# Layer 0's routing and base weights as two products of 324 columns, and x stores ahead of the key loads

### What does this kernel compute?

```python
# layer 0: base weights, routing, low-rank experts
base = jnp.einsum('btd,od->bto', x, W)                    # W 512 x 512
logits = jnp.einsum('btd,ed->bte', x, Wr) + bias          # Wr 8 x 512
topw, topi = jax.lax.top_k(logits, 2)
gates = sum(one_hot(topi) * softmax(topw)[..., None])     # 8 gates
h = jnp.einsum('btd,erd->bter', x, A)                     # A 8 x 16 x 512
x = x + base + 2.0 * jnp.einsum('bter,bte,eor->bto', h, gates, B)
# layer 1: x = x + x @ W1.T + 0.5 * (x @ A1[id]) @ B1.T
# layer 2: attention over 512 cached keys and 128 new ones, 32 query and 8 key heads
q, k, v = rope(rmsnorm(x @ Wq.T)), rope(rmsnorm(x @ Wk.T)), x @ Wv.T
# ... scores, softmax, values, output weights
# layer 3: x = x + x @ W3.T + b + 2.0 * (x @ A3[slot]) @ B3[slot]
```

### Which lines change?

The weights of layer 0 are laid out as 648 columns for each chunk of the contraction: 136 of routing, then 512 of base. From batch 1 on these are two products of 324 columns (`route` does the first, with 188 base columns in it, `times_w0` the second). The base no longer shares a bank with the low-rank product: VectorE adds the base in two operations (`add_base`), and the low-rank product goes to MB, with an addition of its own. MB is also the bank of layer 2's first key and value projection, which brings new waits. The gating of the next batch goes ahead of VectorE's copies of the low-rank and of the transposed results. On SyncE's queue the store of x of batch 4 and the load of X for the second step go ahead of the first loads of keys, values and masks. Two short orders in the last steps change as well. Helpers that only rename operands are left out of the diff.

```diff
...
@@ -265,7 +265,19 @@
     flat_tabs = tabs[:, :, :, :].rearrange("p b n d -> p (b n d)")
     part_raw = [Wraw[:, 0:KC * AR]] + [flat_tabs[:, i * DM:(i + 1) * DM] for i in range(2 * KC)]
     part_n = [KC * AR] + [DM] * (2 * KC)
-    part_hi_lo = [(WH[:, WG + a:WG + a + n], WL[:, WG + a:WG + a + n]) for a, n in zip(part_at, part_n)]
+    MIX = AR + DM
+    BELOW = MIX // 2 - AR
+
+    def part_hi_lo(i):
+
+        if i == 0:
+            return [t[:, WG:WG + KC * MIX].rearrange("p (c n) -> p c n", c=KC)[:, :, 0:AR] for t in (WH, WL)]
+        at = WG + (i - 1) * MIX + AR if i <= KC else WG + part_at[i]
+        return [t[:, at:at + DM] for t in (WH, WL)]
+
+    def part_of(i):
+        return part_raw[i].rearrange("p (c n) -> p c n", c=KC) if i == 0 else part_raw[i]
+
     piece_raw = [flat_tabs[:, i * WPIECE:(i + 1) * WPIECE] for i in range(6)] + [Wraw[:, :]] * 2
     flat_vh = [VH[:, 0:KC, :], VL[:, 0:KC, :]]
     B0_parts = [t.rearrange("p a b -> p (a b)") for t in flat_vh]
@@ -275,7 +287,16 @@
     x1 = [QTP[:, 1, part, :] for part in range(2)]
     H = [(OH[:, u * NH:(u + 1) * NH], OL[:, u * NH:(u + 1) * NH]) for u in range(2)]
     low1 = [(OH[:, u * T:(u + 1) * T], OL[:, u * T:(u + 1) * T]) for u in range(2, 4)]
-    route_banks, base_banks = [t[:, 0:AR] for t in SP[::-1]], [t[:, DM:2 * DM] for t in SP[::-1]]
+    route_banks, mix_banks = [t[:, 0:AR] for t in SP[::-1]], [t[:, 0:MIX // 2] for t in SP[::-1]]
+    whole = slice(0, DM)
+    two_parts = slice(0, BELOW), slice(BELOW, DM)
+
+    def base_parts(k):
+
+        t = SP[1 - k % 2]
+        if k == 0:
+            return ((t[:, DM:2 * DM], whole),)
+        return tuple(zip((t[:, AR:MIX // 2], t[:, DM:DM + MIX // 2]), two_parts))
     h_bank, xT_bank, y_bank = PP[0][:, 0:T], PP[1][:, :], MA[:, :]
     select1 = v["select"][:, 0, :]
 
@@ -497,14 +518,6 @@
                     for s in range(2 * k - 2, 2 * k):
                         if 0 < k < 5:
                             store_chunk(Step(0, s))
-                    if k == 4:
-                        load_kT(Step(0, 0))
-                        load_kT(Step(0, 1))
-                        load_v(Step(0, 0))
-                        sp.wait_ge(mask_stored, 16)
-                        load_mask(Step(0, 0))
-                        load_mask(Step(0, 1))
-                        store_chunk(Step(0, NCH))
                     store_x(k)
                     if k == 0:
                         load_rows(4)
@@ -514,6 +527,14 @@
                         load_first_piece(7)
                     if k in (3, 4):
                         load_x(Step(0, k - 3))
+                    if k == 4:
+                        load_kT(Step(0, 0))
+                        load_kT(Step(0, 1))
+                        load_v(Step(0, 0))
+                        sp.wait_ge(mask_stored, 16)
+                        load_mask(Step(0, 0))
+                        load_mask(Step(0, 1))
+                        store_chunk(Step(0, NCH))
                 load_x(Step(0, 2))
                 store_chunk(Step(0, NCH + 1))
                 sp.wait_ge(w_split, 1)
...
@@ -989,12 +1010,12 @@
                     high_x(k + 2)
                 if k == 7:
                     q_squares(Step(0, 0))
+                if k + 1 < B:
+                    second_weight(k + 1)
                 if k > 0:
                     high_low(k - 1)
                 if k > 1:
                     high_yT(k - 2)
-                if k + 1 < B:
-                    second_weight(k + 1)
                 if k == 3:
                     act.wait_ge(angles, 1)
                     act.activation(sinv, red, ACT.Sin).then_inc(sines, 1)
...
@@ -1319,10 +1340,17 @@
                 dve.wait_ge(hT_high, k + 1)
                 dve.tensor_tensor(H[k % 2][1], h_bank, f32(H[k % 2][0]), ALU.subtract).then_inc(hT_split, 1)
 
+            def add_base(k):
+                dve.wait_ge(base_done, k + 1)
+                dve.wait_ge(rows_in[row_of[k]], 16)
+                for bank, some in base_parts(k):
+                    last = dve.tensor_tensor(row(k)[:, some], bank, row(k)[:, some], ALU.add)
+                last.then_inc(base_added, 1)
+
             def add(k):
                 dve.wait_ge(lora_done, k + 1)
-                dve.wait_ge(rows_in[row_of[k]], 16)
-                dve.tensor_tensor(row(k), base_banks[k % 2], row(k), ALU.add).then_inc(added, 1)
+                dve.wait_ge(base_added, k + 1)
+                dve.tensor_tensor(row(k), MB[:, :], row(k), ALU.add).then_inc(added, 1)
 
             def low_x1(k):
                 dve.wait_ge(x1_high, k + 1)
@@ -1347,16 +1375,17 @@
                     low_x1(k - 1)
                 if k + 1 < B:
                     choose(k + 1)
+                add_base(k)
                 if k + 2 < B:
                     low_x(k + 2)
                 if k == 7:
                     q_rope_mults(Step(0, 0))
+                if k + 1 < B:
+                    gate(k + 1)
                 if k > 0:
                     low_low(k - 1)
                 if k > 1:
                     low_yT(k - 2)
-                if k + 1 < B:
-                    gate(k + 1)
                 if k == 7:
                     kT(Step(0, 0))
                 add(k)
@@ -1445,6 +1474,7 @@
                 else:
                     pe.wait_ge(first_split, NPIECE // 2 + 1)
                     pe.wait_ge(x_loaded[j.half], 16)
+                    pe.wait_ge(added, B - 1)
                 for c in range(KC):
                     last = matmul3(pe, kv_bank, x_of(j, c), weights(j, W_KV + c * 2 * D, 2 * D), c == 0, c == KC - 1)
                 last.then_inc(kv_proj, 1)
@@ -1462,6 +1492,8 @@
             def kn_transpose(j):
                 pe.wait_ge(k_ready, j.n + 1)
                 pe.wait_ge(kv_read, j.n + 1)
+                if j.fixed and j.n == 0:
+                    pe.wait_ge(added, B)
                 if j.at(-3).exists:
                     pe.wait_ge(o_added, j.n - 2)
                 pe.transpose(kv_bank[:, 0:T], knew[:, :], ident[:, :]).then_inc(knT_done, 1)
@@ -1618,15 +1650,16 @@
                 last_transpose(0)
                 score(now, 1)
                 p_transpose(last, 2)
-                last_transpose(1)
                 score(now, 2)
                 o_project(before, 0)
                 p_transpose(last, 3)
                 pv(last, 0)
+                last_transpose(1)
+                o_project(before, 1)
                 score(now, 3)
+                o_project(before, 2)
+                o_project(before, 3)
                 last_times_a(0)
-                for h in range(1, REP):
-                    o_project(before, h)
                 p_transpose(last, 4)
                 for t in range(1, KT):
                     pv(last, t)
@@ -1664,27 +1697,27 @@
             def parts_of(pair, c):
                 return [t[:, c * T:(c + 1) * T] for t in pair]
 
+            def mixed(c, a, b):
+                return [t[:, WG + c * MIX + a:WG + c * MIX + b] for t in (WH, WL)]
+
             def route(k):
                 pe.wait_ge(x_split, k + 1)
                 if k == 0:
                     pe.wait_ge(part_split, 1)
                 ge(pe, gated, k - 1)
+                ge(pe, base_added, k - 1)
+                n = MIX // 2 if k else AR
                 for c in range(KC):
-                    at = WG + W_AR + c * AR
-                    last = matmul3(pe, route_banks[k % 2], parts_of(x0[k % 2], c), (WH[:, at:at + AR], WL[:, at:at + AR]), c == 0,
+                    last = matmul3(pe, mix_banks[k % 2][:, 0:n], parts_of(x0[k % 2], c), mixed(c, 0, n), c == 0,
                                    c == KC - 1)
                 last.then_inc(routed, 1)
 
             def times_w0(k, chunks):
-                if chunks[0] == 0:
-                    pe.wait_ge(x_split, k + 1)
-                    ge(pe, added, k - 1)
                 for c in chunks:
                     if k == 0:
                         pe.wait_ge(part_split, 2 + c)
-                    at = WG + W_BASE0 + c * DM
-                    last = matmul3(pe, base_banks[k % 2], parts_of(x0[k % 2], c), (WH[:, at:at + DM], WL[:, at:at + DM]), c == 0,
-                                   False)
+                    last = matmul3(pe, base_parts(k)[-1][0], parts_of(x0[k % 2], c),
+                                   mixed(c, MIX // 2 if k else AR, MIX), c == 0, c == KC - 1)
                 if chunks[-1] == KC - 1:
                     last.then_inc(base_done, 1)
 
@@ -1697,7 +1730,11 @@
                 pe.wait_ge(hT_split, k + 1)
                 if k == 0:
                     pe.wait_ge(b_split, 1)
-                matmul3(pe, base_banks[k % 2], H[k % 2], B0_parts, False, True).then_inc(lora_done, 1)
+                ge(pe, added, k)
+                if k == B - 1:
+                    pe.wait_ge(k_mults, 1)
+                    pe.wait_ge(kv_read, 1)
+                matmul3(pe, MB[:, :], H[k % 2], B0_parts, True, True).then_inc(lora_done, 1)
 
```

(16 more changed lines are left out.)

### What did one profiled run look like?

How to read it: one execution, slowest core, us unless ns; L and a number is a source line. 1 busy time by engine, 2 the same in 40 slices (tenths; PEclk the granted TensorE clock), 3 DMA queues, 4 the chain that set the end, 5 groups by cost and what they waited for, 6 DMA issues and landing times.

```text
span 1229.7 us, 28247 instructions
## 1 busy us (share of the span) xinstructions
PE 1209.4 (98%) x7132; PEld 1055.8 (86%) x7132; DVE 898.9 (73%) x2225; ACT 748.9 (61%) x2012; POOL 734.7 (60%) x904
## 2 busy tenths in 40 slices
PE   8998999999999999999999999999999999999998
PEld 6876888888888888888888888888888888888787
DVE  5574877777777777777777777777777777777743
ACT  3524666666666666666666666666667666666631
POOL 4884656666666666666666666666666666663421
PEclk9999999999999999999999999999999999999999
DMA  6678755445555545555445555455555545552101
GB/s 208 226 268 255 210 165 149 140 145 164 155 163 148 145 145 158 156 162 153 143 143 159 158 160 156 142 144 155 160 158 149 149 143 156 164 154 61 40 17 53
DMA packets 235709, 186.77 MB, mean 152 GB/s; under 512 B 142362, under 2 KB 185122, under 8 KB 235682
## 3 DMA queue, kind: packets, MB, share of 16 engines
q1 hardware_dynamic: 225026, 148.68, 41.9%
q0 software_dynamic: 10080, 36.70, 8.7%
q10 hardware_dynamic: 576, 1.05, 0.2%
HBM read 143.39 MB, written 43.00 MB: 152 GB/s over the span
## 4 chain that ended last, share of the span: by engine, by line
PE 89%; POOL 3%; DMA 3%; SPq 1%; DVE 1%; issue 1%; ACT 0%; ACTq 0%; POOLq 0%; DVEq 0%
PE SP L77 12%; PE SP L78 12%; PE SP L79 12%; PE PP L1497 11%; PE MB L77 7%; PE MB L79 7%; PE MB L78 7%; PE MA L77 6%; PE MA L79 6%; PE MA L78 6%; PE SP L1459 2%; POOL WL L161 1%; DMA chunk<-in_kv_chunks,chunk_rows 1%; DMA v_pages<-chunk 1%; DMA KR<-in_kv_chunks,chunk_rows 1%
## 5 line engine op out<-in xcount | busy, mean ns | idle before, releaser
L839 ACT ACTIVATE PH<-PP 128x512 fp32r<-128x512 f32 x320 | 190.3, 596 | 241.8 <-PE MA L79 175.9
L602 POOL TENSOR_SCALAR S<-S,rinv 128x640 f32<-128x640 f32 x256 | 204.5, 799 | 201.2 <-DVE rinv L1126 200.4
L1111 DVE CUSTOM_DVE_ANT_0 S<-SP,mask 128x640 f32<-128x640 f32 x256 | 209.6, 819 | 76.8 <-PE SP L79 69.1
L1130 DVE TENSOR_TENSOR PL<-PP,PH 128x512 fp32r<-128x512 f32 x320 | 218.6, 683 | 38.7 <-ACT PH L839 35.7
L828 ACT ACTIVATE S<-S,nbias,rstd 128x640 f32<-128x640 f32 x256 | 234.7, 917 | 9.1 <-DVE nbias L1120 9.0
L1497 PEld LDWEIGHTS PP<-ident,S 128*128 128x128 f32 x1280 | 155.9, 141 | 35.5 <-DVE PL L1130 0.8
L1497 PE MATMUL PP<-ident,S 128*128 128x128 f32 x1280 | 181.3, 272 | 0.6 <-DVE PL L1130 0.6
L77 PE MATMUL SP<-KTP,QTP 128*128 128x320 f32 x512 | 170.0, 332 | 1.1 <-DVE QTP L1097 0.6
L78 PE MATMUL SP<-KTP,QTP 128*128 128x320 f32 x512 | 158.4, 309 | 0.0
L79 PE MATMUL SP<-KTP,QTP 128*128 128x320 f32 x512 | 158.0, 309 | 0.0
L77 PE MATMUL MA<-PH,VH 128*128 128x512 f32 x320 | 141.7, 443 | 0.4 <-DVE PL L1130 0.3
(11 more groups left out here) (211 smaller groups left out, 2938.4 us busy)
## 6 DMA issues: line engine op xcount, KB each, us to landing
X<-x_parts SPq DMA_DIRECT2D x64, 512.0 KB, 4.2
Wraw<-in_W SPq DMA_DIRECT2D x63, 320.0 KB, 3.3
kT_pages<-chunk SPq DMA_DIRECT2D x66, 256.0 KB, 2.5
v_pages<-chunk SPq DMA_DIRECT2D x66, 256.0 KB, 2.8
KR<-kT_pages SPq DMA_DIRECT2D x64, 256.0 KB, 4.9
VR<-v_pages SPq DMA_DIRECT2D x64, 256.0 KB, 2.9
mask<-mask_rows SPq DMA_DIRECT2D x64, 128.0 KB, 3.2
x_parts<-KTP SPq DMA_DIRECT2D x12, 256.0 KB, 3.2
```

Source lines behind the costliest of these rows:

```text
L602: pool.tensor_scalar(S[:, j.half, h, :], S[:, j.half, h, :], rinv[:, j.half, h:h + 1], 1.0, ALU.mult, ALU.mult).then_inc(probs, 1)
L839: act.activation(P_parts(t)[0], pT_banks[t % 2], ACT.Copy).then_inc(p_high, 1)
L1111: dve.tensor_tensor_reduce(out=halves(S[:, j.half, h, :]), in0=halves(score_bank)[:, :, 0:NK // 2], in1=halves(mask[:, j.half, :]), scale=1.0,
L1130: dve.tensor_tensor(P_parts(t)[1], pT_banks[t % 2], f32(P_parts(t)[0]), ALU.subtract).then_inc(p_split, 1)
```

### How long did it take before?

| | |
|---|---|
| median of 3 runs | 1232.7 us (1227.83 to 1234.89) |
| the profiled execution's own time | 1231.31 us |
| its span | 1229.7 us |
| TensorE busy (PE) | 1209.4 us, 98% |
| VectorE, ScalarE, GpSimd busy | 898.9, 748.9, 734.7 us |
| mean granted clock | 0.995 |
| 90 to 105 us: PE busy of 15 us, DMA share | 10.56 us, 0.89 |
| 105 to 120 us: PE busy, granted clock | 14.56 us, 0.89 |
| median landing of a key load (KR) | 4.9 us |

### Faster or slower?

Run time stayed within half a per cent, down by 0.34%.

The changed kernel takes 1227.28 us against 1231.15 us for the kernel before on the same chips: 3.87 us less, a ratio of 0.9966 (95% interval 0.996 to 0.9972).

A forecast was written before the change was run, and what follows sets the result against it. The prediction took TensorE, busy 98% of the span, as the bound, with most idle time before 125 us. Savings of 4.6 + 1 + 0.3, about 5.9 us, gave 1226.8 us, between 1222 and 1232.

The forecast's parts named there:

- The sum: Whole kernel: 4.6 us for the wait, 1 for reduced clock and 0.3 for the rest, about 5.9 us saved.
- the beginning: Span before 125 us, said to hold most of TensorE's idle time; 4.6 us of wait and about 1 of clock to go.
- the rest: All savings besides the wait for X and the clock behind it: 0.3 us at the end.
- The wait of TensorE for X: Second step's queries: TensorE's 4.6 us stand for X goes, as X lands before TensorE asks at about 100.5 us.
- The reduced clock behind the stall: TensorE behind the wait for X, clock 0.89 between 105 and 120 us: about 1 us goes with the wait.
- The wider products: Products of 324 columns: 3.7 us instead of 4.28, 0.6 us for each of seven batches, little expected at the end.
- The earlier gating: Batch 4: removes a stall of about 2 us, with little of it expected at the end.
- the chain that the prediction named: First keys, landing near 98 us, then in order key split, two additions, query split and normalised key.
- The way to the other side: Early x traffic of 768 KB delays keys, new MB waits and additions hold TensorE: about 1235 us; slower given 0.06.

### Why the time came out as forecast for the wrong reason

The cause of the gain is the new order of the last steps, and the prediction gave it next to nothing. With nothing but this order put back, the changed kernel took 1230.22 us, 0.8 us under the kernel before and within the uncertainty of no difference; the kernel before with this order alone took 1228.06 us against 1231.02, so about 3 of the 3.87 us. TensorE no longer stands 1.87 us for VectorE's copy at 1165 us, and no longer runs the following 4 us at a granted clock near half (0.54 and 0.61).

**The sum.** The forecast was 1226.8 us, and 1227.28 was measured, within the range; the sum behind it doesn't hold, and that the two lie 0.5 us apart is luck. The forecast takes 5.9 us from 1232.7, a median of three runs; over twenty runs the kernel before took 1231.15, and the gain was 3.87. The sum put 5.6 us on the beginning (4.6 for a wait, 1 for the clock behind it) and 0.3 us on the rest. Everything but the last steps measured about 0.8 us, not told apart from nothing, and the last steps about 3.

**The wait of TensorE for X, 4.6 us, was to go, and with it 4.6 us of the time.** The wait went: X was issued at 89.44 us instead of 99.71 and landed before TensorE asked, and the first step's keys were transposed 5.47 us earlier. That its length would then come off the time is the step that failed. The lead was 0.26 us one step later, less than what two executions differ by (about 1 us). TensorE next stood 3.21 us for the copy of batch 7's x, with 2.64 us of the lead left behind the wait, and the rest went in the slow stretch that followed (0.63 us behind at 115 us). That copy stood on ScalarE behind a weight piece, issued at 100.27 us as before and landed at 105.8, because it came in the queue behind the key loads. With ScalarE's copy of this piece put behind its copy of batch 7's x the kernel took 1226.93 us, no better than the change: the second piece, whose place in the queue follows a gather and a store of pages, then held ScalarE for 5.28 us. With the copies of both pieces put behind the work of the second step, that step came 5.68 us ahead, but TensorE then stood 3.55 us for the first step's normalised probabilities, 3.29 of it by that edit's own order, and the time was 1228.39 us. The prediction took the removed wait for the gain and did not ask what the same queue delivers next, and when. In the changed kernel the queue's next store of pages, at 109.6 us, comes even later than before (108.1 us). It waits for a gather that no matmul speeds up, and the gather waits for the store ahead of it, which the new order itself put back: that store went out at 99.33 us instead of 97.36, and the gather began at 105.24 instead of 102.54. From 140 us on TensorE is busy for all of the next 1000 us in both kernels, so the lead wasn't lost there but before: at the third step, 137 us, it was 0.23 us.

**The reduced clock behind the stall was to give 1 us.** It gave none, and took more than it gave. The wait of 3.21 us that ended at 107.8 us was followed by a granted clock of 0.50 from 108 to 114 us, a longer stretch than the slow one of before, which lay between 104 and 110 us (0.90, 0.50 and 0.74 in stretches of 2 us); 3.3 us of the lead went in it. The Trainium skill, in "TensorE: Matmul & The Clock Gate", Part 1: The HAM clock gate, says that the clock has two levels, 1.2 and 2.4 GHz, and falls to the lower when the engine is idle. The trace agrees: a matmul of 512 columns cost 0.43 us from start to start behind the wait at 1165 us and 0.23 us elsewhere.

**The wider products were to save 0.6 us a batch, little of it seen at the end.** The size held, 0.64 us in the timeline (3.64 instead of 4.28). That little of it is seen at the end held too, but the first place where it was lost is another than forecast. At the start of slot 7 TensorE was 4.4 us ahead (its transposition of x at 86.37 instead of 90.78 us); VectorE then stood 4.48 us for GpSimd's tables, which were ready at the same time as before (the last one began at 86.83 instead of 86.99), and TensorE stood 2.24 us at 92.0 behind it. At the transposition of the first queries 1.9 us of the 4.4 were left (98.05 against 99.96). There the chain that the prediction named took over: the first keys released ScalarE's split at 98.75 us, VectorE's split, two additions, the query split and the normalised key followed from 99.41 to 102.1, and TensorE stood 2.10 us for the last.

**The earlier gating was to remove a stall of about 2 us.** TensorE's wait of 1.93 us for VectorE's gate at 65.9 us and the slow clock behind it are gone; waits of 0.98 and 1.51 us came in nearby, at full clock.

**The rest, the last steps among it, was given 0.3 us.** The last steps measured about 3 us, ten times as much. The wait that they lose stood in the trace of before, 1.87 us ahead of the transposition of layer 3's second batch, as one row far from the beginning, where the prediction looked. This term was put at next to nothing without a reading of that row. From 1170 us on TensorE waits almost nowhere in either kernel (14.9 of 15 us busy between 1170 and 1185, and one wait of 0.3 us in all to the end), so what is saved there is kept.

**The way to the other side was that the early x traffic delays the keys, and that the new waits and additions hold TensorE.** The keys were delayed by a little. The traffic is 1024 KB and not 768: two stores of 256 KB and a load of 512. The issue of the two key loads took 4.50 us instead of 2.10, and they landed 7.5 to 7.9 us from their issue instead of 4.2 to 5.4, so that keys issued 1.55 us earlier landed no earlier. ScalarE's split of the first keys still came 5.4 us earlier than before (98.75 instead of 104.15 us), because it had stood behind the x store. Of the rest TensorE's waits for VectorE's addition of the low-rank product are seen, 1.2 us in all, 0.98 of them at 62.4 us, where the kernel before has 0.5 us for its single addition; no run measured what they cost.

What stays open is which wait bounds the second and third steps once the copies of the weight pieces are moved: the third step's keys and the normalisation were late together in the run that moved both. What the order of TensorE and the copies of the other engines are each worth in the last steps stays open too.

### What carries over to other kernels?

Follow a removed wait past the place where it stood: mark one event of each stage in both traces and see at which stage the lead goes. A lead in a start-up stage is worth only what the waits behind it leave, here those for later transfers of the same queue, while a short wait with an engine that is busy from there to the end counts in full, with its slow clock on top. A lead in two single traces is compared with what two executions differ by, here 1 us. A change of several parts needs each part timed alone, even when the sum agrees with the forecast.

### What did the runs show of the hardware?

TensorE's granted clock was 0.54 and 0.61 in the two stretches of 2 us behind a wait of 1.87 us, with one of 0.59 us shortly ahead of it, so that the whole cost about 3.3 us where the longest row shows 1.87. With the old order of the last steps in the changed kernel, a wait of 1.88 us was followed by 0.50 between 1169 and 1171 us. The length of a wait alone doesn't tell: in the changed kernel the clock stayed at 1.00 in the stretches of 2 us behind waits of 2.24 us (at 92.0 us) and 2.10 us (at 102.2), and behind waits of 0.98 and 1.51 us that ended at 62.4 and 67.3 us.

The issue of two transfers on SyncE's queue stretched from 2.10 to 4.50 us when, at its start, two x stores and a load of 512 KB were still under way, with a DMA share of 1.05 between 88 and 92 us; an instruction that issues transfers isn't of fixed length.
